# Expert outputs of a gated block: rounded weights and their rest as one operand of 512 columns

## The edit

The rounded weights and their rest lie beside each other in one buffer, and one matmul of 512 columns moves both against `hh`; a second one of 256 columns adds `hl` times the rounded weights to the first half. Each output tile takes a whole bank, 5 and 6 in turn, and gives its own signal. The two halves of the bank are added on VectorE, the bias with the first addition.

```diff
--- before.py
+++ after.py
@@ -219,8 +219,7 @@
 
         w1h = sb("w1h", [P, 2, DC, HID], F32R)
         w1l = sb("w1l", [P, 2, DC, HID], F32R)
-        w2h = sb("w2h", [P, 2, HC, D], F32R)
-        w2l = sb("w2l", [P, 2, HC, D], F32R)
+        w2s = sb("w2s", [P, 2, HC, 2, D], F32R)
         xg = sb("xg", [P, 2, UT, D + E])
         w_u = sb("w_u", [P, 4, UT])
         g_ix = sb("g_ix", [P, 2, UT], U32)
@@ -336,6 +335,7 @@
         hh_done = sem("hh_done")
         hl_done = sem("hl_done")
         y_ps = sem("y_ps")
+        yl_done = sem("yl_done")
         yb_done = sem("yb_done")
         yw_done = sem("yw_done")
         six_done = sem("six_done")
@@ -812,8 +812,8 @@
                     act.wait_ge(g1_ps, 2 * HC * (e - 1))
                 nc.scalar.copy(w1h[:, k], w_raw1[:]).then_inc(w1h_done, 1)
                 if later(e, 2):
-                    act.wait_ge(y_ps, 2 * 2 * (e - 1))
-                nc.scalar.copy(w2h[:, k], w_raw2[:]).then_inc(w2h_done, 1)
+                    act.wait_ge(y_ps, 2 * UT * (e - 1))
+                nc.scalar.copy(w2s[:, k, :, 0], w_raw2[:]).then_inc(w2h_done, 1)
 
             def keep_weights(i, r):
                 u, k = 4 * i + r, r % 2
@@ -843,8 +843,7 @@
             def weigh_y(i, r):
                 u, k = 4 * i + r, r % 2
                 for j in range(UT):
-                    if j % 2 == 0:
-                        act.wait_ge(yb_done, 2 * u + j // 2 + 1)
+                    act.wait_ge(yb_done, UT * u + j + 1)
                     if later(u, 2):
                         act.wait_ge(y_st, 16 * UT * (u - 1))
                     nc.scalar.mul(y_w[:, k, j], y_b[:, k, j], w_u[:, r % 4, j:j + 1]).then_inc(yw_done, 1)
@@ -1105,16 +1104,15 @@
                     pe.wait_ge(w2l_done, 2 * i + r // 2 + 1)
                 pe.wait_ge(hl_done, HC * (u + 1))
                 for j in range(UT):
-                    if j % 2 == 0 and later(u, 1):
-                        pe.wait_ge(yb_done, 2 * (u - 1) + j // 2 + 1)
+                    if later(u, 1) or j >= 2:
+                        pe.wait_ge(yb_done, UT * u + j - 1)
                     js = slice(j * P, (j + 1) * P)
-                    o = ps[:, 5 + j // 2, (j % 2) * D:(j % 2 + 1) * D]
+                    bank = 5 + j % 2
                     for m in range(HC):
-                        nc.tensor.matmul(o, hh[:, k, m, js], w2h[:, wk, m], start=(m == 0), stop=False)
-                        nc.tensor.matmul(o, hh[:, k, m, js], w2l[:, wk, m], start=False, stop=False)
-                        last = nc.tensor.matmul(o, hl[:, k, m, js], w2h[:, wk, m], start=False, stop=(m == HC - 1))
-                    if j % 2 == 1:
-                        last.then_inc(y_ps, 1)
+                        nc.tensor.matmul(ps[:, bank, :], hh[:, k, m, js], w2s[:, wk, m].rearrange("p a d -> p (a d)"),
+                                         start=(m == 0), stop=False)
+                        last = nc.tensor.matmul(ps[:, bank, 0:D], hl[:, k, m, js], w2s[:, wk, m, 0], start=False, stop=(m == HC - 1))
+                    last.then_inc(y_ps, 1)
 
             def pe_unit(i, r):
                 for stage, lag in ((hidden, 1), (turn_x, 0), (outputs, 2)):
@@ -1514,7 +1512,7 @@
                 dve.wait_ge(w1h_done, e + 1)
                 nc.vector.tensor_tensor(w1l[:, k], w_raw1[:], w1h[:, k].bitcast(F32), ALU.subtract).then_inc(w1l_done, 1)
                 dve.wait_ge(w2h_done, e + 1)
-                nc.vector.tensor_tensor(w2l[:, k], w_raw2[:], w2h[:, k].bitcast(F32), ALU.subtract).then_inc(w2l_done, 1)
+                nc.vector.tensor_tensor(w2s[:, k, :, 1], w_raw2[:], w2s[:, k, :, 0].bitcast(F32), ALU.subtract).then_inc(w2l_done, 1)
 
             def rest_x(i, r):
                 u, k = 4 * i + r, r % 2
@@ -1525,7 +1523,7 @@
             def split_h(i, r):
                 u, k = 4 * i + r, r % 2
                 if later(u, 2):
-                    dve.wait_ge(y_ps, 2 * (u - 1))
+                    dve.wait_ge(y_ps, UT * (u - 1))
                 for m in range(HC):
                     dve.wait_ge(gelu_done, HC * u + m + 1)
                     nc.vector.tensor_copy(hh[:, k, m], hf[:, m % 3]).then_inc(hh_done, 1)
@@ -1534,12 +1532,15 @@
 
             def bias_y(i, r):
                 u, k = 4 * i + r, r % 2
-                for j in range(UT // 2):
-                    dve.wait_ge(y_ps, 2 * u + j + 1)
+                for j in range(UT):
+                    bank = 5 + j % 2
+                    dve.wait_ge(y_ps, UT * u + j + 1)
                     if later(u, 2):
                         dve.wait_ge(yw_done, UT * (u - 1))
-                    nc.vector.tensor_tensor(y_b[:, k, 2 * j:2 * j + 2], ps[:, 5 + j, :].rearrange("p (a d) -> p a d", d=D),
-                                            b2_all[:, bass.ds(2 * i + r // 2, 1)].broadcast_to([P, 2, D]), ALU.add).then_inc(yb_done, 1)
+                    nc.vector.tensor_tensor(y_b[:, k, j:j + 1], ps[:, bank, D:2 * D].unsqueeze(1),
+                                            b2_all[:, bass.ds(2 * i + r // 2, 1)], ALU.add).then_inc(yl_done, 1)
+                    dve.wait_ge(yl_done, UT * u + j + 1)
+                    nc.vector.tensor_tensor(y_b[:, k, j], ps[:, bank, 0:D], y_b[:, k, j], ALU.add).then_inc(yb_done, 1)
 
             def dve_unit(i, r):
                 for stage, lag in ((split_h, 1), (rest_x, 0), (rest_w, 0), (bias_y, 2)):
```

## The program it belongs to

```python
disp = jnp.zeros((E, cap, D)).at[e_flat, p_flat].add(x_rep * kmask[:, None])      # E=8, cap=1024, D=256
h = jax.nn.gelu(jnp.einsum('ecd,edh->ech', disp, w1) + b1[:, None, :], approximate=False)  # H=1024
y = jnp.einsum('ech,ehd->ecd', h, w2) + b2[:, None, :]
yk = y[e_flat, p_flat]
out = (yk * w[:, None]).reshape(N, K, D).sum(axis=1)
```

## The kernel as it stood

| what | value |
|---|---|
| time, median of 3 | 615.85 us (615.47 to 616.28) |
| the profiled execution | 615.61 us, its span 613.7 us |
| mean granted TensorE clock | 0.956 |
| TensorE matmuls, busy | 531.0 us, 87% of the span |
| VectorE, busy | 382.3 us, 62% |
| ScalarE, busy | 279.7 us, 46% |
| GpSimd, busy | 299.8 us, 49% |
| one scatter on GpSimd (line 666) | 1618 ns, 64 of them |
| one addition of the bias on VectorE (line 1541) | 690 ns, 32 of them |

### Profiler output for the unedited kernel

The page is one execution under the profiler, slowest core; times in us unless marked ns, Lnnn a source line. Parts: engine busy times, 40 slices in busy tenths (PEclk is TensorE's granted clock), DMA queues, the critical chain, the costliest instruction groups (busy, mean ns, idle before and its releaser), DMA issues.

```text
span 613.7 us, 15566 instructions
## 1 busy us (share of the span) xinstructions
PE 531.0 (87%) x6053; PEld 460.4 (75%) x6053; DVE 382.3 (62%) x846; ACT 279.7 (46%) x495; POOL 299.8 (49%) x422
## 2 busy tenths in 40 slices
PE   7987678878643268999999999999999999999992
PEld 6874566666413146989989989889889889899892
DVE  5945989989749636853853853853853764764610
ACT  3663567666535524542542542632632632632410
POOL 7601566565625672073464563563554554541244
PEclk9997999999995678999999999999999999999997
DMA  8902133334720135036236236236226336320233
GB/s 269 352 23 42 53 93 101 98 121 125 264 70 1 17 88 179 4 59 167 53 52 172 53 46 179 52 43 180 53 34 182 59 34 181 61 34 4 32 35 35
DMA packets 55558, 56.80 MB, mean 93 GB/s; under 512 B 12896, under 2 KB 51264, under 8 KB 55376
## 3 DMA queue, kind: packets, MB, share of 16 engines
q1 hardware_dynamic: 43216, 39.00, 20.1%
q0 software_dynamic: 12288, 17.05, 17.3%
HBM read 37.68 MB, written 18.35 MB: 91 GB/s over the span
## 4 chain that ended last, share of the span: by engine, by line
PE 71%; DVE 7%; POOL 7%; ACT 6%; issue 5%; DMA 2%; SPq 1%; ACTq 0%; DVEq 0%; POOLq 0%
PE ps L1115 10%; PE ps L1113 10%; PE ps L1114 10%; PE ps L1097 10%; PE ps L1099 10%; PE ps L1098 10%; PE ps L1082 2%; ACT xn L763 2%; PE ps L921 2%; ACT decay L747 2%; PE ps L893 1%; PE ps L1013 1%; POOL x_rstd L597 1%; PE ps L904 1%; POOL xg L654 1%
## 5 line engine op out<-in xcount | busy, mean ns | idle before, releaser
L666 POOL DMA_INDIRECT out_dram<-y_w,s_ix x64 | 103.5, 1618 | 162.0 <-ACT y_w L850 150.0
L1113 PE MATMUL ps<-w2h,hh 128*128 128x256 f32 x512 | 145.2, 284 | 0.0
L1115 PE MATMUL ps<-w2h,hl 128*128 128x256 f32 x512 | 144.1, 281 | 0.0
L1114 PE MATMUL ps<-w2l,hh 128*128 128x256 f32 x512 | 144.0, 281 | 0.0
L840 ACT ACTIVATE hf<-ps,b_cols 128x512 f32<-128x512 f32 x128 | 88.1, 689 | 81.3 <-PE ps L1099 80.4
L1097 PE MATMUL ps<-xh,w1h 128*128 128x512 f32 x256 | 101.8, 398 | 2.9 <-DVE xl L1523 2.9
L1098 PE MATMUL ps<-xl,w1h 128*128 128x512 f32 x256 | 101.6, 397 | 0.0
L1099 PE MATMUL ps<-xh,w1l 128*128 128x512 f32 x256 | 101.6, 397 | 0.0
L1114 PEld LDWEIGHTS ps<-w2l,hh 128*128 128x128 f32 x512 | 96.4, 188 | 0.0
L1113 PEld LDWEIGHTS ps<-w2h,hh 128*128 128x128 f32 x512 | 96.4, 188 | 0.0
L1115 PEld LDWEIGHTS ps<-w2h,hl 128*128 128x128 f32 x512 | 96.4, 188 | 0.0
(11 more groups left out here) (196 smaller groups left out, 853.0 us busy)
## 6 DMA issues: line engine op xcount, KB each, us to landing
w_raw<-in_L_ffn_w_dram SPq DMA_DIRECT2D x16, 1024.0 KB, 7.3
x_all<-in_x_dram SPq DMA_DIRECT2D x8, 512.0 KB, 8.2
c_all<-in_ctx_dram SPq DMA_DIRECT2D x8, 512.0 KB, 8.6
xn_scratch<-xn SPq DMA_DIRECT2D x16, 256.0 KB, 2.4
out_dram<-x_all SPq DMA_DIRECT2D x8, 512.0 KB, 3.8
v_low<-in_ctx_dram SPq DMA_DIRECT2D x32, 64.0 KB
out_dram<-zero_tile SPq DMA_DIRECT2D x1, 1024.0 KB, 10.7
b_all<-in_L_ffn_b_dram SPq DMA_DIRECT2D x1, 1024.0 KB, 6.3
```

Of the source, the lines that this page charges most:

```text
L666: nc.gpsimd.indirect_dma_start(out, bass.IndirectOffsetOnAxis(ap=s_ix[:, k, j:j + 1], axis=0), y_w[:, k, j], None, compute_op=ALU.add).the ...
L1113: nc.tensor.matmul(o, hh[:, k, m, js], w2h[:, wk, m], start=(m == 0), stop=False)
L1114: nc.tensor.matmul(o, hh[:, k, m, js], w2l[:, wk, m], start=False, stop=False)
L1115: last = nc.tensor.matmul(o, hl[:, k, m, js], w2h[:, wk, m], start=False, stop=(m == HC - 1))
```

## On the chip

Run time went up by 4.0%.

The changed kernel takes 639.67 us, the median of six runs (638.19 to 642.88), against 615.66 us before in six runs (614.24 to 616.28): 1.0404 times as long, 95% interval 1.0369 to 1.0438. That is slower, by 24.0 us. The profiled execution took 638.19 us, its span is 636.4 us, 22.7 us more than the 613.7 us before.

What follows compares the result with a forecast made beforehand. TensorE was taken to set the time in the expert stage. From 615.85 us, 19 of pauses and 9 of clock loss were added, 3 of steps and 1.5 at the end subtracted: about 639.5 us, range 630 to 645.

Steps and rivals of the forecast that it cites:

- The length of the pause: Expert stage, third output tile: TensorE stands still from 398.6 to 401.35, 2.75 us, in seven units, 19 us.
- TensorE never waits in this stage: Expert stage before the change: TensorE sets the time, its matmuls following each other by steps of 0.119 or 0.232 us.
- The clock behind it: After the pauses: granted clock falls to 0.50, losing some 1.7 us of work; if most of seven do, 9 us more.
- The steps saved: Output tiles: 24 short steps, 2.86 us, become eight long and eight short, 2.81 us; over 64 tiles at most 3 us less.
- The shorter end: After the last matmul: one scatter left and not two, about 1.5 us gained, less what the second addition costs.
- The way in which it could have been faster: Third tile's bank: VectorE's release not needed in time, no wait, saved steps and shorter tail give 611.5 us; faster 0.03.

## Afterwards

### Why the prediction was right

**The main cause.** The kernel became 24.0 us slower because two banks of PSUM, the memory into which TensorE writes its sums, used in turn, make TensorE wait for VectorE in the middle of a unit. The third tile of outputs needs the first tile's bank, and in seven units VectorE is still making the rest of the next expert's w2 when that bank is full. TensorE stood idle for 2.6 to 2.7 us each time, 18.4 us in all, and behind five of the seven pauses its clock fell as well. With a third bank and nothing else different the kernel took 611.43 us instead of 639.67 us. That it is the rests of the weights which keep VectorE is read from its timeline; no run gave VectorE another order.

**The length of the pause.** The forecast was that TensorE stands still for 2.75 us in seven units, 19 us. The profile has 2.59 to 2.67 us of idle time ahead of each third tile, but it counts from a modelled end; by the distance between starts a pause is 2.8 us (49.4 us from one such unit to the next against 46.6 us with three banks), about 19.6 us for seven. The mechanism was right: VectorE becomes free where the trace before has it, plus two additions of 0.42 us, which measured 0.42 us each. The hit within 0.1 us owes something to luck. The forecast put the start of the outputs at 393.0 us, where the trace before has 392.73; with that the same working gives 3.0 us. In the changed kernel the additions ended 8.47 us after the start of the outputs and not 8.62, and the two tiles took 5.70 us and not 5.62. The Trainium skill gives an fp32 addition of two tensors with N elements per partition a time of (N+151)/0.96 ns in "VectorE: DVE Perf Modes", section "The TRN2 errata — SBUF-src ops pay a fixed extra latency per instruction". The estimate by that formula for 256 columns is 0.424 us, and the trace agrees with its 0.42 us.

**TensorE never waits in this stage.** This held only after the stage's start. The kernel before has two waits for VectorE there, 2.9 us in all, the longer of 1.89 us until 238.66; the changed kernel has the same 2.9 us, so the difference does not depend on it.

**The clock behind it.** The forecast took 9 us, most of seven falls at about 1.7 us. In the profiled execution the granted clock fell to 0.50, which is 1.2 GHz, behind five of seven pauses, and each fall made the stretch to the next pause 1.5 us longer (50.9 instead of 49.4 us): 7.5 us. A fall costs less than the 1.7 us of the forecast, as a pair of matmuls took 0.64 us at the low clock, which is less than twice its 0.351 us. With the same wait filled by matmuls of constants the kernel took 631.75 us, 7.9 us less. The Trainium skill describes in "TensorE: Matmul & The Clock Gate", section "HAM oscillation — how this bites in real kernels", a loop that waits in every round, for longer and for a DMA, and so starts each round at the slower clock. The trace agrees in part: two of the seven pauses left the clock at 1.00, and behind four of the other five the first matmuls still ran at full speed.

**The steps saved.** The forecast of at most 3 us was sound: a pair of 512 and 256 columns takes 0.351 us where three of 256 took 0.357 us, and with three banks the merged operand took 611.43 us against 613.9 us for separate passes, 2.5 us. The gain is small because the columns moved are the same: one step of 512 columns takes 0.232 us, two of 256 take 0.238 us.

**The shorter end.** About 1.5 us was forecast, 1.7 us measured (11.8 us from the last matmul to the end before, 10.1 us after).

**The way in which it could have been faster.** It needed VectorE to empty the bank in time, for 611.5 us. With two banks that did not happen, as VectorE works through its program in order. The number itself was that of the kernel without the wait: with three banks it took 611.43 us.

The sum of the forecast was 639.5 us, and the median is 639.67 us. The agreement is closer than the terms, and that part is luck: for the profiled execution the pauses were put about 0.6 us too low, the clock 1.5 us too high and the steps about 1 us too high, and its expert stage began 0.9 us early, which is no effect of the change that the forecast had. That execution took 638.19 us, the shortest of the six. How often the clock fell in the longer ones no timeline shows; the two longest (642.59 and 642.88 us) had a mean granted clock of 0.927 and 0.933 where it had 0.947, but one of 638.83 us had 0.930.

### What to carry to other kernels

When a change makes an accumulation take more PSUM, count in how many tiles each bank comes round again, and look in the trace at what the engine that empties it is doing at that moment, in every unit and not on average: VectorE was 62% busy before the change and still 2.8 us late after it. A third bank was free and turned 24 us of loss into 4 us of gain, with less than 0.1 us to spare in the units with rests. A pause of TensorE is priced by starts and with the clock behind it: here 2.6 us of idle time in the profile cost 3.9 us on average, (19.6 + 7.5) / 7, and matmuls of constants into an unused bank won the clock's part of it back when the wait itself could not be removed. Merging the moving operands of two passes that share their weights saves little by itself where the passes already follow each other without a gap, 2.5 us in 512 merged pairs here (611.43 against 613.9 us).

### What was not expected of the hardware

The clock can fall in the middle of dense work. After the pause of the changed kernel that ended at 411.07 four pairs ran at full speed, and the slow ones began at 412.57; after the one that ended at 511.40 the first matmul was slow already (0.70 us where it was 0.50 us elsewhere). Two pauses of 2.59 us were followed by no fall, another of 2.59 us by one. So the length of a pause alone did not decide it. The kernel before has the same picture once: TensorE was idle for 1.89 us until 238.66, and the slow matmuls began at 239.47.

The changed kernel's six runs spread over 4.7 us (638.19 to 642.88), the four with the pause filled over 1.2 us (631.47 to 632.67). Part of such a spread is there without any of these pauses: the kernel before spread over 4.0 us in fifteen runs (613.27 to 617.23). What decides whether the clock falls was not tried.
